# An attention block on one core: the low halves of z made by VectorE, and one more tile summed by GpSimd

## What was changed

GpSimd adds seven tiles, not six, in unit 1 of each image, so SUM1 has one tile product less (two products of four matmuls each, where there were three). The low parts of z are subtracted on VectorE inside the loop over images, in slots 12 and 14 behind the maxima and the layernorm's scaling, where GpSimd subtracted them in slots 11 and 12. The two images of the opening keep GpSimd's subtraction.

```diff
-POOL_TILES = (7, 6, 7, 7)
+POOL_TILES = (7, 7, 7, 7)
...
-Z_LO = {11: 0, 12: 1}
+Z_LO = {12: 0, 14: 1}
...
             def step(b):                                   (GpSimd)
                 for s in range(SLOTS):
-                    if s in Z_LO and has(b, "ln1"):
-                        z_lo(b, Z_LO[s])
...
+            def z_lo(b, h):                                (VectorE)
+                dve.wait_ge(z_hi_ready, HALVES * (b + 2) + h + 1)
+                for k in range(KB):
+                    last = nc.vector.tensor_tensor(z1[1][:, k, half[h]], x1[:, k, half[h]], z1[0][:, k, half[h]],
+                                                   ALU.subtract)
+                last.then_inc(z1_ready, 1)
...
                     if s in NORMALISE and s not in NORMALISE_FIRST and has(b, LAYERNORM_PART[NORMALISE[s][0]]):
                         normalise(b, *NORMALISE[s])
+                    if s in Z_LO and has(b, "ln1"):
+                        z_lo(b, Z_LO[s])
```

More of the change, by code:

```diff
@@ L671, in normalise, with z_lo @@
                 last.then_inc(aux_used[var[0]], 1)
+            def z_lo(b, h):
+                dve.wait_ge(z_hi_ready, HALVES * (b + 2) + h + 1)
[3 more added lines that the diff above has]
+                last.then_inc(z1_ready, 1)
             def qk_lo(n, par, i, made, hi_too):
```

## What the kernel has to compute

```python
x_tok = transpose(x.reshape(B, C, H * W), (0, 2, 1))          # B=16, C=256, 1024 tokens
res = layernorm(x_tok, norm_w, norm_b)
q, k, v = (einsum('bsc,hcd->bshd', res, W) + b for each of Q, K, V)   # 8 heads of 32
attn = softmax(einsum('bshd,bthd->bhst', q, k) / sqrt(C), axis=-1)
o = einsum('bshd,hdc->bsc', einsum('bhst,bthd->bshd', attn, v), O_W) + O_b + x_tok
m = layernorm(o, ln2_w, ln2_b)
out = gelu(m @ W1.T + b1, approximate=False) @ W2.T + b2 + o
```

## Baseline

| | |
|---|---|
| time, median of 3 runs | 2292.08 us (2289.74 to 2293.25) |
| the profiled execution's own time | 2289.65 us |
| its span | 2287.6 us |
| TensorE (PE) busy | 2166.3 us, 95% |
| GpSimd (POOL) busy | 1843.4 us, 81% |
| VectorE (DVE) busy | 1715.4 us, 75% |
| ScalarE (ACT) busy | 1533.9 us, 67% |
| mean granted TensorE clock | 0.986 of full |
| chain that ended last | PE 75%, ACT 10%, DVE 10%, issue 4%, POOL 1% |

### Its profile

How to read it: one execution, slowest core, us unless ns; L and a number is a source line. 1 busy time by engine, 2 the same in 40 slices (tenths; PEclk the granted TensorE clock), 3 DMA queues, 4 the chain that set the end, 5 groups by cost and what they waited for, 6 DMA issues and landing times.

```text
span 2287.6 us, 32502 instructions
## 1 busy us (share of the span) xinstructions
PE 2166.3 (95%) x12240; PEld 732.6 (32%) x12240; DVE 1715.4 (75%) x1516; ACT 1533.9 (67%) x2619; POOL 1843.4 (81%) x552
## 2 busy tenths in 40 slices
PE   6788999999999999999999999999999999998988
PEld 3322333333333333323333333333333333332222
DVE  6777777777777777777777777777777777776745
ACT  3466776767677676766767677676766767666663
POOL 3578979989897998979889897998989799787820
PEclk8799999999999999999999999999999999999999
DMA  4101112111111211111121111211111120111100
GB/s 107 32 22 45 38 38 65 47 55 30 38 56 47 65 42 45 44 38 56 47 64 30 43 42 47 65 47 51 34 38 56 47 65 20 46 47 37 56 1 37
DMA packets 66009, 104.64 MB, mean 46 GB/s; under 512 B 23872, under 2 KB 24640, under 8 KB 65856
## 3 DMA queue, kind: packets, MB, share of 16 engines
q1 hardware_dynamic: 65856, 102.57, 15.9%
HBM read 35.14 MB, written 16.78 MB: 23 GB/s over the span
## 4 chain that ended last, share of the span: by engine, by line
PE 75%; ACT 10%; DVE 10%; issue 4%; POOL 1%; SPq 0%; DMA 0%; ACTq 0%; DVEq 0%; POOLq 0%
PE scores_pv L842 34%; PE aux_ps L842 32%; PE scores_q L842 9%; DVE maxima L689 6%; ACT expo L594 4%; ACT pair_sum L513 1%; ACT hidden L599 1%; DVE x L670 1%; ACT L639 1%; ACT L599 1%; DVE z L661 1%; POOL exp_sum L379 1%; ACT hidden L506 1%; DVE y L718 1%; DVE attended L713 0%
## 5 line engine op out<-in xcount | busy, mean ns | idle before, releaser
L594 ACT ACTIVATE expo<-scores_pv 128x512 f32<-128x512 f32 x2048 | 1150.3, 597 | 510.9 <-PE scores_pv L842 498.3
L689 DVE TENSOR_REDUCE maxima<-scores_q 128x3 f32<-128x1536 f32 (+1 forms) x677 | 1180.4, 1744 | 335.7 <-PE scores_q L842 332.8
L379 POOL TENSOR_TENSOR exp_sum<-exp_sum,expo 128x2048 f32<-128x2048 f32 x294 | 1332.5, 4532 | 39.1 <-ACT expo L594 1.7
L842 PE MATMUL scores_pv<-q_stack,k_stack 97*128 97x512 f16 x2048 | 701.4, 385 | 41.0 <-ACT expo L594 33.0
L842 PE MATMUL scores_pv<-expo,v_tok 128*32 128x512 f32 x4096 | 547.0, 606 | 0.0
L379 POOL TENSOR_TENSOR exp_sum<-expo 128x2048 f32<-128x2048 f32 x62 | 281.2, 4536 | 250.8 <-PE aux_ps L842 238.1
L842 PEld LDWEIGHTS scores_pv<-q_stack,k_stack 97*128 97x128 f16 x2048 | 186.3, 97 | 662.2 <-ACT expo L594 491.6
L842 PE MATMUL scores_q<-k_hi,q_hi 32*128 32x512 f16 x2015 | 266.6, 386 | 42.4 <-DVE maxima L689 40.7
L842 PEld LDWEIGHTS scores_q<-k_hi,q_hi 32*128 32x128 f16 x2015 | 68.6, 91 | 392.1 <-issue 351.5
L842 PE MATMUL aux_ps<-pair_sum,mean_ones 128*128 128x256 f32 x496 | 144.2, 398 | 16.7 <-DVE x L670 7.1
L842 PE MATMUL aux_ps<-attended,wo 128*128 128x512 f32 x256 | 133.2, 605 | 2.2 <-DVE attended L713 2.2
(11 more groups left out here) (105 smaller groups left out, 1869.0 us busy)
## 6 DMA issues: line engine op xcount, KB each, us to landing
x<-in_x_dram SPq DMA_DIRECT2D x16, 1024.0 KB, 5.0
q_stack<-q_hi SPq DMA_DIRECT2D x256, 64.0 KB, 2.0
k_stack<-k_hi SPq DMA_DIRECT2D x256, 64.0 KB, 2.0
y<-in_x_dram SPq DMA_DIRECT2D x15, 1024.0 KB, 5.0
out_dram<-y SPq DMA_DIRECT2D x30, 512.0 KB, 2.8
k_stack<-k_lo SPq DMA_DIRECT2D x128, 64.0 KB, 2.0
q_stack<-q_lo SPq DMA_DIRECT2D x128, 64.0 KB, 2.0
x<-in_x_dram SPq DMA_DIRECT2D x2, 512.0 KB, 4.2
```

What stands on the lines that cost most here:

```text
L379: add(exp_sum[:], first, expo[:, t % RING], ALU.add).then_inc(tiles_added, 1)
L594: nc.scalar.activation(expo[:, s % RING, j, :], scores_t[:, (COL_TILES * s + j) % BANKS_T, :], ACT.Exp, scale=SCALE).then_inc(exp_ready, 1)
L689: nc.vector.tensor_reduce(maxima[:, of[0]:of[-1] + 1], banks[:, 0:len(of), :], AX.X, ALU.max).then_inc(max_ready, 1)
L842: return nc.tensor.matmul(dst, lhs, rhs, start=start, stop=stop, skip_group_check=True)
```

## Timing with the edit

Change in run time: +5.8%.

The changed kernel takes 2424.95 us (median of 4 runs, 2423.17 to 2426.01) against 2292.66 us for the kernel before in the same comparison: ratio 1.0576, 95% interval 1.0558 to 1.0595. That is 132.3 us more. The profiled execution has a span of 2422.6 us, and a mean granted TensorE clock of 0.968 (before 0.986).

What follows compares the result with a forecast made beforehand. The prediction took TensorE to bound the kernel around the change. Slots 12 and 14 lose 9 us an image for 14 images, 126 us, less 14 us from the shorter sums: about +112 us, 2404 us, range 2325 to 2445.

Steps and rivals of the forecast that it cites:

- the subtractions collide with GpSimd, instruction by instruction: Slots 12 and 14: VectorE's subtractions and GpSimd's SBUF work each wait for a whole instruction of the other; 1.64 against 0.68 us.
- the pair of subtractions in slot 14: Slot 14: first part waits out the rest of one GpSimd addition, second a whole one, some 8 us; QK2 stands about 6.
- the maxima of slot 13 and the projection QK0: Slot 12's subtractions start inside GpSimd's third addition, so the maxima of slot 13 and QK0 come 2 to 3 us late.
- the shorter SUM1: Sums of unit 1 on TensorE: eight of 24 instructions go, 0.9 us an image, 14 us over 16 images.
- the loss is the sum of the standing times: Loop images: the delays of slots 12 and 14 add to 9 us an image, 126 us for 14 images.
- the estimate of +112 us: Whole kernel: 126 us lost in slots 12 and 14, less 14 us gained from the shorter sums of unit 1.
- 9 us an image for the two waits: Slot 12's delay of 2 to 3 us and QK2's stand of about 6 us in slot 14, together.
- all 14 images lose alike: Loop over images: 9 us lost in each of 14 images, 126 us.
- GpSimd's trade of the subtractions for a tile is about even: GpSimd: two pairs of subtractions traded for one tile addition of 4.5 us, about even, with slack behind it.
- The stated way to the other side: Ports shared without long blocking, VectorE's 2.7 us an image fits its idle time, 14 us gained: 2279 us; faster 0.14.

## Review

### Why the prediction was right, and which term it left out

The main cause: in the changed kernel VectorE's subtractions, which read two operands from SBUF, wait for the end of the GpSimd instruction under way, which reads SBUF too, and TensorE waits for them. They take 2.99 us on average where such a subtraction takes 0.68 us undisturbed, and TensorE stands 94.2 us for them; behind the longest of these waits its matmuls then run at a lower granted clock. With reductions of one SBUF operand in their place (the subtraction left out, all else as in the change) each took 0.68 us, and the kernel took 2287.86 us instead of 2424.95 us.

The prediction was 2404 us, slower, with a range to 2445 us; 2424.95 us lies inside. Point by point:

- That the subtractions collide with GpSimd, instruction by instruction. Right. It was read from one instruction of the opening, 1.64 us beside 0.68 us for the one ahead of it. In the loop the two of slot 14, in the image looked at, each ended about 0.55 us after the GpSimd addition that they met. With the additions cut in four pieces of the same bytes, the longest subtraction fell from 5.0 to 1.77 us and the kernel took 2322.29 us. The Trainium skill, SBUF — State Buffer, Who interferes with whom, says that a VectorE instruction with two SBUF inputs contends with a GpSimd instruction that reads SBUF, and one with a single SBUF input outside the two-port modes does not; the 2.99 and the 0.68 us agree with both.
- That the pair of subtractions in slot 14 would take some 8 us, and QK2, the projection that waits for them, stand about 6 us. Right: 7.79 and 5.75 us.
- That the maxima of slot 13 and the projection QK0 would come 2 to 3 us late. Nearly right: counted from the start of the unit the maxima came 2.1 us late and QK0 1.0 us (its second half 1.9), and slots 13 and 14 took 2.09 us more.
- That the shorter SUM1, the matmuls that finish the sums of unit 1, gives 0.9 us in each of 16 images, 14 us. Right in size where it acts: 1.85 us instead of 2.71. But it does not come through everywhere. With the collision taken away the kernel was 7.6 us faster than before, not 14. In that run unit 1 was 0.84 us shorter in each of the 14 images with subtractions, 11.8 us. In the last two images, which prepare no later one, it got longer: 31.15 us instead of 29.42 and 32.82 instead of 30.38, as SUM1 there starts only 0.1 us behind the end of GpSimd's seventh tile. Unit 2 of the first image took 34.77 us instead of 32.78. Together that leaves about 6 us.
- That the loss is the sum of the standing times. This is where the estimate of +112 us fell short of the measured +132.3. It priced QK2's wait at its own length, and put at nothing what the wait does to the work behind it: in one image 5.85 us at a granted clock of 0.55 (most of it at the lower of the two levels, 1.2 GHz, with matmuls of 0.63 us) where the same 21 matmuls took 3.36 us at 1.00 and 0.38 us each. This term is 2.49 us there, and about 1 us less in every second image. With useless matmuls put into the wait the clock stayed at 1.00 and the kernel took 2405.16 us, 20 us less. The estimate came as near as it did partly by luck: it had 9 us an image for the two waits, which came to 7.84 us (2.09 and 5.75), and so made up part of the term that it left out.
- That all 14 images lose alike. Nearly: the first image of the loop lost 13.0 us (unit 1 took 47.25 us instead of 34.24), and the 13 others with subtractions lost 117.6 us together, 9.0 each, with the gain of SUM1 already taken off (the terms of the prediction give 9 less 0.9, 8.1). With 1.7 us in the last image but one and 2.4 us in the last this makes 134.7 us; the spans of the two profiled executions differ by 135.0 us (2422.6 and 2287.6). The length of a unit is taken here from its first addition in the trace to that of the next unit.
- That GpSimd's trade of the subtractions for a tile is about even, with slack behind it. Right for the pair of changes except in the last two images, where the slack is missing, but the two halves need each other: with the seventh tile and the subtractions both on GpSimd the kernel took 2342.85 us, because SUM1 waited 2.69 us for GpSimd and then ran 3.53 us at a granted clock of 0.52.
- The stated way to the other side, VectorE's time fitting its idle time for 2279 us, comes near the run with one SBUF operand, 2287.86 us. It failed on the second operand in SBUF.

### What to carry to other kernels

Before work is moved from GpSimd to VectorE, look at where its operands lie: two in SBUF, while GpSimd works on SBUF operands, can cost the length of GpSimd's instruction, here up to 5.0 us for 0.68 us of work, and where two such operations stood in a row, each met a GpSimd instruction. If that can't be avoided, shorter GpSimd instructions shorten the wait (2425 to 2322 us here). One SBUF operand instead of two removes it (2288 us, in a run that left the subtraction out; no run here has a form with one SBUF operand that gives the same result). A new wait of TensorE is to be priced with the slower matmuls behind it as well as by its length.

### What was not expected of the hardware

- The prediction read each engine as waiting for a whole instruction of the other, and turns do pass like that: two subtractions one behind the other on VectorE did not run together, GpSimd's next addition went between them. Not expected was how little GpSimd pays. That addition took 4.76 us instead of 4.54, and a pair sum that met a subtraction 1.73 us instead of 1.28: 0.22 and 0.45 us more, less than the 0.68 us of a subtraction. Against the run with one SBUF operand VectorE was busy 128.8 us longer (1876.1 and 1747.3 us), GpSimd 20.6 us (1874.5 and 1853.9 us).
- The work behind a wait of TensorE of 2.69 us ran at a granted clock of 0.52, in the run with both jobs on GpSimd, and useless matmuls put into the wait of 5.75 us made the changed kernel 20 us faster.
